# A decoder layer on one core: three turns for a chunk become four, with a new order of steps for each engine

## The diff under test

A chunk now takes four turns: l is chunk n - 3, and its last scores, values, sums, division, projection and norm follow one turn after its other attention steps. There are eleven turns, and every engine has an order of its own for the second, third, full, draining, attention and last turn. The fillers of the full turns go; those of the setup and the last turn are placed anew. Scores by query take four steps with both banks each, where they took eight with one. The additive maxima sit in two groups of 32 rows instead of 16 rows. `kT` has two buffers and takes the projection itself, where a copy stood between. The weights of the last block are transposed in turn two, into the four attention banks, where a separate block stood between turns two and three. Six parameter loads and the output bias (eight issues) go to ScalarE's queue, and the weights of the last block have a semaphore of their own.

```diff
-            turn(2, 1, None, 3)
-            between()
-            for n in range(3, CH):
-                turn(n, n - 1, n - 2, n + 1)
-            turn(CH, CH - 1, CH - 2, None)
-            turn(None, CH, CH - 1, None)
-            before_last()
-            turn(None, None, CH, None)
+            for t in range(2, CH + 4):
+                turn = (second_turn if t == 2 else third_turn if t == 3 else full_turn if t <= CH else
+                        draining_turn if t == CH + 1 else attention_turn if t == CH + 2 else last_turn)
+                turn(chunk(t), chunk(t - 1), chunk(t - 2), chunk(t - 3), chunk(t + 1))
...
+            for k in PAR_OF_SP:
+                sp.dma_start(prow[k:k + 1, :], par[k].rearrange("(a c) -> a c", a=1)).then_inc(s.par_in, 16)
             for k in range(4):
                 sp.dma_start(wn[:, W_K + k, :], att_w[k]).then_inc(s.w1_in, 16)
...
-            def scores_by_query(m, u):
+            def scores_by_query(m, t):
...
-                if u >= 2:
-                    pe.wait_ge(s.nmax, 8 * m + (u - 9))
-                t, half = divmod(u, 2)
+                if t >= 1:
+                    pe.wait_ge(s.nmax, 4 * m + (t - 4))
                 for q in range(2):
                     seq = 2 * t + q
-                    last = mm(ST[half][T * q:T * (q + 1), :], q_bf[ROWS[half], T * seq:T * (seq + 1)],
-                              Kbd[ROWS[half], :, T * seq:T * (seq + 1)])
+                    for half in range(2):
+                        last = mm(ST[half][T * q:T * (q + 1), :], q_bf[ROWS[half], T * seq:T * (seq + 1)],
+                                  Kbd[ROWS[half], :, T * seq:T * (seq + 1)])
...
-                    for j in range(NPAIR):
-                        half, jj = divmod(j, NPAIR // 2)
+                    for jj in range(NPAIR // 2):
                         at = N // 2 * q + T * jj
-                        last = mm(ST[half][:, at:at + T], selT[:, 2 * j:2 * j + 2, :].rearrange("p a t -> p (a t)"),
-                                  nmT[:, now], False, True)
+                        for half in range(2):
+                            group = slice(GROUP * half, GROUP * (half + 1))
+                            last = mm(ST[half][:, at:at + T],
+                                      selT[group, 2 * jj:2 * jj + 2, :].rearrange("p a t -> p (a t)"),
+                                      nmT[group, now], False, True)
...
             def first_turn():
                 normed1(1)
+                keep_busy(9, RB)
                 pe.wait_ge(s.setup_ready, 1)
                 key(1)
+                receptance(1)
+                weights_of_phase_1(range(1, 3))
                 value(1)
-                receptance(1)
-                weights_of_phase_1()
+                weights_of_phase_1(range(3, FFN_GROUP))
+                bias_of_context()
+                busy_between_turns(1, 24)
                 output1(1)
                 pe.wait_ge(s.setup_ready, CB_READY)
-                keep_busy(24, RB)
...
             def context_key(n):
                 act.wait_ge(s.kp_psum, n)
-                f(key_next, RC, ACT.Identity, bias=col(BK)).then_inc(s.key_next, 1)
...
+                after_last(act, s.k_bf, n)
+                if n > 2:
+                    act.wait_ge(s.st_psum, 4 * (n - 2))
+                f(kT[n % 2], RC, ACT.Identity, bias=col(BK)).then_inc(s.key_next, 1)
...
-            def maximum_score(m, u):
-                t, half = divmod(u, 2)
-                dve.wait_ge(s.sa_psum, 8 * m + (u - 7))
-                v.tensor_reduce(nm[:, t, 8 * half:8 * (half + 1)], ST[half].rearrange("p (h t) -> p h t", t=T),
-                                AX.X, ALU.max, negate=True).then_inc(s.nmax, 1)
+            def maximum_score(m, t):
+                dve.wait_ge(s.sa_psum, 4 * m + (t - 3))
+                v.tensor_reduce(nm[:, t, :].rearrange("p (g r) -> p g r", r=HR)[:, 0:MROWS // HR:GROUP // HR, :],
+                                ps[:, 6:8, :].rearrange("p g (h t) -> p g h t", t=T), AX.X, ALU.max,
+                                negate=True).then_inc(s.nmax, 1)
```

More of the change, by code:

```diff
@@ L69, in __init__ @@
         self.w_in = new("w_in")
+        self.wq_in = new("wq_in")
         self.par_in = new("par_in")
@@ L509, in transposed_x3, with early_x3, weights_of_phase_1 @@
                 last.then_inc(s.x3T_psum, 1)
[L511 to L529, removed]
+            def early_x3(m, n):
+                pe.wait_ge(s.x3max, n)
+                if n == 1:
+                    pe.wait_ge(s.x2, CH)
+                if n == 2:
+                    pe.wait_ge(s.rclip, CH)
+                if n == 3:
+                    pe.wait_ge(s.qT, CH)
+                if n == 4:
+                    pe.wait_ge(s.x1T, CH)
+                if n > 4:
+                    pe.wait_ge(s.x3T_early, n - 4)
+                transposed_x3(n, ps[:, (n - 1) % 4, :])
+            def weights_of_phase_1(groups):
+                for g in groups:
+                    if g == 1:
+                        pe.wait_ge(s.w_in, 16 * LOADS)
                     if g >= 3:
@@ L538, in weights_of_phase_1, with weights_of_phase_2 @@
                 mm(DEN[:, 0:C], onesr[:, :], bor[:, :], False, True).then_inc(s.setup_psum, 1)
-            def weights_of_phase_2():
+            def weights_of_phase_2(n, g):
                 pe.wait_ge(s.wq_steps, 6)
[L542 to L550, removed]
+                weights(g, OTHER_BANKS[g - FFN_GROUP])
             def transposes(bank, src, done):
@@ new lines, in third_turn @@
+            def third_turn(n, k, m, l, following):
+                run(output1, k)
+                run(normed1, n)
+                run(transposed_x1, m)
+                run(query, m)
+                run(key, n)
+                run(context, k)
+                run(receptance, n)
+                run(normed2, k)
+                run(scores_by_query, m, 0)
+                run(context_key, k)
+                run(scores_by_query, m, 1)
+                run(hidden2, k, 0)
+                run(scores_by_query, m, 2)
+                run(hidden2, k, 1)
+                run(hidden2, k, 2)
+                run(scores_by_query, m, 3)
+                run(hidden2, k, 3)
+                run(value, n)
+                run(maxima, m)
+                run(gate2, k)
+                run(scores, m, 0)
+                run(output2, k)
+                run(scores, m, 1)
+                run(context_value, k)
+                run(scores, m, 2)
@@ new lines, in full_turn @@
+            def full_turn(n, k, m, l, following):
+                run(values, l, 0)
+                run(values, l, 1)
+                run(output1, k)
+                run(scores, l, 3)
+                run(normed1, n)
+                run(values, l, 2)
+                run(values, l, 3)
+                run(values, l, 4)
+                run(values, l, 5)
+                run(values, l, 6)
+                run(values, l, 7)
+                run(sums, l)
+                run(key, n)
+                run(transposed_x1, m)
+                run(value, n)
+                run(query, m)
+                run(receptance, n)
@@ L762, in turn, with draining_turn @@
                 run(maxima, m)
-                if k is None:
-                    busy_in_last_turn(3)
-                run(receptance, n)
+                run(gate2, k)
                 run(scores, m, 0)
+                run(output2, k)
+                run(scores, m, 1)
+                run(context_value, k)
+                run(scores, m, 2)
+            def draining_turn(n, k, m, l, following):
+                run(values, l, 0)
+                run(output1, k)
+                run(scores, l, 3)
+                run(values, l, 1)
+                run(values, l, 2)
+                run(values, l, 3)
+                run(values, l, 4)
+                run(values, l, 5)
+                run(values, l, 6)
+                run(values, l, 7)
+                run(sums, l)
+                run(transposed_x1, m)
+                run(query, m)
+                run(context, k)
+                run(normed2, k)
+                run(scores_by_query, m, 0)
+                run(context_key, k)
+                run(scores_by_query, m, 1)
+                run(output3, l)
+                run(hidden2, k, 0)
+                run(scores_by_query, m, 2)
+                run(hidden2, k, 1)
+                run(hidden2, k, 2)
+                run(scores_by_query, m, 3)
+                run(hidden2, k, 3)
+                run(maxima, m)
@@ L795, in turn, with attention_turn @@
-                if m is None:
-                    busy_between_turns(n, 10)
-                run(transposed_x1, k)
-                run(busy_between_turns, CH if n is None else n, 0 if k is None else 3)
-                run(query, k)
+            def attention_turn(n, k, m, l, following):
+                run(values, l, 0)
+                run(values, l, 1)
+                run(values, l, 2)
+                run(values, l, 3)
```

(227 more changed lines are left out.)

342 lines of the change are left out of this document (186 added, 156 removed).

## The program it belongs to

```python
h = ln(x);  xk, xv, xr = h * tm + shift(h) * (1 - tm)           # three mixes
x2 = x + (sigmoid(xr @ Wr.T) * wkv(xk @ Wk.T, xv @ Wv.T)) @ Wo.T  # wkv: a scan over 64 steps
h = ln(x2); xk, xr = mixes of h and shift(h)
y = x2 + sigmoid(xr @ Fr.T) * (relu(xk @ Fk.T) ** 2 @ Fv.T)     # 512 hidden
x = ln(x + y)
q = x @ Wq.T + bq;  k, v = ctx @ Wk.T + bk, ctx @ Wv.T + bv     # 16 heads of 8, 64 x 64 scores
x = ln(x + softmax(q k / sqrt(8)) v @ Wo.T + bo)
xq = quantised(x)                # 16 bits, one scale, from the largest |x| of all tokens
up, gate = quantised(xq @ Wup.T), quantised(xq @ Wgate.T)       # one scale each, again over all
x = ln(x + quantised(quantised(gate * sig(gate)) * up) @ Wdown.T)
```

## Where the time went without the edit

| | |
|---|---|
| median of 3 runs | 524.13 us (523.82 to 526.57) |
| profiled execution | 526.05 us, span 524.3 us, granted clock 0.933 |
| busy: PE, DVE | 411.0 us (78%), 357.3 us (68%) |
| busy: ACT, POOL | 306.8 us (59%), 179.9 us (34%) |
| DMA queues | one queue for all transfers, 11.16 MB, 7.2% of 16 engines' span |
| chain that ended last | PE 35%, DVE 30%, ACT 15%, POOL 9%, issue 5% |

### Its profile

How to read it: one execution, slowest core, us unless ns; L and a number is a source line. 1 busy time by engine, 2 the same in 40 slices (tenths; PEclk the granted TensorE clock), 3 DMA queues, 4 the chain that set the end, 5 groups by cost and what they waited for, 6 DMA issues and landing times.

```text
span 524.3 us, 9626 instructions
## 1 busy us (share of the span) xinstructions
PE 411.0 (78%) x3759; PEld 235.4 (45%) x3759; DVE 357.3 (68%) x720; ACT 306.8 (59%) x436; POOL 179.9 (34%) x296
## 2 busy tenths in 40 slices
PE   1478969999999999999999999888899750104883
PEld 0134544474563663753754745644444310001683
DVE  5185782986976966958949852340366799799684
ACT  2142654676765865866766666443376995395472
POOL 5035245156065174273383160220100233000197
PEclk9969998999999999999999999999999995555997
DMA  2700001001010010010010100000000000000023
GB/s 81 230 1 1 0 11 42 1 11 43 1 32 23 1 32 21 1 36 18 4 42 10 33 20 11 3 20 3 1 1 0 1 0 1 0 0 0 1 61 101
DMA packets 17255, 11.77 MB, mean 22 GB/s; under 512 B 2861, under 2 KB 15162, under 8 KB 17210
## 3 DMA queue, kind: packets, MB, share of 16 engines
q1 hardware_dynamic: 17210, 11.16, 7.2%
HBM read 5.91 MB, written 2.10 MB: 15 GB/s over the span
## 4 chain that ended last, share of the span: by engine, by line
PE 35%; DVE 30%; ACT 15%; POOL 9%; issue 5%; SPq 3%; DMA 2%; POOLq 0%; DVEq 0%; ACTq 0%
PE ps L487 33%; DVE mx L1630 7%; ACT x3T_all L875 5%; ACT arena L875 4%; POOL rr L1193 3%; DVE arena L1636 3%; DVE lnst L1366 3%; DVE nm L1517 2%; DVE trio L1416 2%; ACT work L875 2%; ACT x_all L875 2%; DMA x_all<-in_x 2%; POOL n2t L1205 2%; DVE mixed L1394 2%; DVE arena L1412 2%
## 5 line engine op out<-in xcount | busy, mean ns | idle before, releaser
L875 ACT ACTIVATE arena<-ps 128x512 f32<-128x512 f32 (+4 forms) x129 | 95.8, 748 | 72.1 <-PE ps L487 66.5
L487 PE MATMUL ps<-selT,identb 128*128 128x512 bf16 x278 | 72.4, 400 | 23.9 <-DVE arena L1641 23.1
L487 PE MATMUL ps<-x3T_all,wT 128*128 128x512 f32 x160 | 76.5, 610 | 7.6 <-ACT arena L875 6.5
L1190 POOL TENSOR_TENSOR ve<-mv,power_c 128x4 f32<-128x4 f32 x40 | 10.1, 252 | 187.4 <-DVE mv L1372 187.4
L875 ACT ACTIVATE work<-arena,qi 128x1536 int16<-128x1536 f32 x32 | 48.7, 1565 | 24.5 <-DVE qi L1618 14.0
L1630 DVE TENSOR_REDUCE mx<-arena 128x1 f32<-128x1536 f32 x32 | 55.2, 1744 | 8.9 <-ACT arena L875 8.9
L1517 DVE TENSOR_REDUCE nm<-ps 128x8 bf16<-128x512 f32 x64 | 42.8, 688 | 21.4 <-PE ps L487 20.9
L487 PEld LDWEIGHTS ps<-selT,identb 128*128 128x128 bf16 x278 | 27.4, 102 | 55.8 <-issue 34.4
L487 PEld LDWEIGHTS ps<-x3T_all,wT 128*128 128x128 f32 x160 | 28.0, 189 | 42.3 <-issue 28.7
L1193 POOL TENSOR_TENSOR rr<-ve,power_c 128x4 f32<-128x4 f32 x40 | 42.6, 1066 | 0.0
L487 PE MATMUL ps<-arena,work 64*64 64x256 f32 x512 | 35.0, 389 | 3.9 <-ACT arena L875 3.1
(11 more groups left out here) (150 smaller groups left out, 791.5 us busy)
## 6 DMA issues: line engine op xcount, KB each, us to landing
work<-in_ctx SPq DMA_DIRECT2D x8, 256.0 KB, 3.0
arena<-work SPq DMA_DIRECT2D x64, 32.0 KB, 1.8
arena<-k_bf SPq DMA_DIRECT2D x64, 16.0 KB
out_dram<-x_tok SPq DMA_DIRECT2D x4, 256.0 KB, 2.3
out_dram<-n2t SPq DMA_DIRECT2D x4, 256.0 KB, 2.3
x_all<-in_x SPq DMA_DIRECT2D x1, 256.0 KB, 2.9
arena<-in_L_attn_f_kw SPq DMA_DIRECT2D x1, 256.0 KB, 3.0
arena<-in_L_attn_f_vw SPq DMA_DIRECT2D x1, 256.0 KB, 3.0
```

The source lines that it names most:

```text
L487: return pe.matmul(o, lhsT, rhs, start=start, stop=stop, skip_group_check=True)
L875: return nc.scalar.activation(o, i, func, bias=bias, scale=scale)
```

## On the chip

Run time went down by 10.7%.

The changed kernel takes 468.99 us (467.83 to 471.19), the one before 524.31 us in the same comparison: a ratio of 0.893 (95% interval 0.889 to 0.897). The forecast of 488 us had the direction; its range, 470 to 510 us, begins 1 us above the measured time.

What follows compares the result with a forecast made beforehand. One chunk's attention done in series was taken to fill each 37.06 us turn; six turns give -24 us, the start about -10, the end about 18 less 20: together about -36, so 488 us, range 470 to 510.

Steps and rivals of the forecast that it cites:

- -24 us for six full turns: Turns of 37.06 us, once attention is split and fillers leave: about 33 us each, some 4 us less in each of six.
- -10 for the start: Before the loop: spreading 9.15 us of fillers and transposes, and a second block of weights, into the turns gives about -10 us.
- -2 for the end: Last turns: one extra turn of values and a norm costs about 18 us; two attention turns before it return about 20.
- attention done in series: Full turn: one chunk's scores, exponentials, values, division, projection and norm, then the next scores, fill 37.06 us; no engine's work does.
- a stretch of 5.91 us of matmuls: On the full turn's chain of waits before the change: said to hold fillers, going by the order of steps.
- The floor of TensorE: Full turn: TensorE's necessary work is 35.95 - 3.3 = about 32.6 us, so a turn was expected near it, at 33 us.

## Afterwards

### Why the prediction was right in direction and short in size

The main cause of the gain is order: the steps of one chunk that waited in front of ready work of another were moved behind it, by one place at the start and by a whole turn in the loop, where this also let the fillers go (matmuls that feed nothing). It shows in two places of nearly the same size. The marks are the starts of the first scan of the time mix on VectorE, a step that each chunk has once. Before chunk 3's scan the changed kernel is 33.6 us ahead, and from there to chunk 8's scan it gains another 27.6 us; the end takes 3.7 us back. With the new start alone and the old orders from turn two on, the kernel took 501.0 us, against 525.0 for the kernel before beside it; with all of the change it took 469.0.

The forecast added up -24 us for six full turns, -10 for the start and -2 for the end, -36 in all; the span fell by 57.5. The step that failed is the term for the start: -10 us was forecast before chunk 3's scan, and the runs showed -33.6. From chunk 3's scan to chunk 8's lie five turn lengths, for which the forecast had -20 against -27.6; for the end it had -2 against +3.7. Of the sixth turn's -4 a part lies on each side, which is small beside the miss at the start.

**The full turns: the mechanism right, the gain too small.** The forecast said that attention done in series filled the turn, that the work of no engine did, and that a turn would fall from 37.06 to 33 us; it fell to 31.83. Of these 5.23 us the wider score steps and key buffers gave 0.66, the order of four turns 2.09 and leaving out the fillers 2.48. That taking out the fillers doesn't do it alone is shown: with only the fillers taken out of the old turns, the kernel became slower, 533.7 us against 525.0. TensorE then waited beside each third norm (the one behind the attention), and its granted clock fell to 0.50. In the new turns the clock stays at 1.00 without fillers, and putting the thirteen back costs 2.48 us a turn and 12.5 us in all. So the fillers are a cost only in the new turns, where TensorE is on the chain; in the old ones they paid for themselves. (The old order with four-step scores and without fillers wasn't run.)

Two things in this part of the forecast were not earned. It did not ask what the fillers were for: that the clock would hold without them was nowhere argued, and was luck. And it read fillers into a stretch of 5.91 us of matmuls on the chain of the kernel before, from 164.73 us on. TensorE's timeline has none there: its eighteen matmuls are ten of the scores by query (from `q_bf`) and eight of products with weights (from `wT`), in turns, and these are the first and the last lines of it:

```profile
164.66 0.40 PE L487 MATMUL ps<-arena,q_bf 64*64 64x512 bf16 x2
164.99 1.13 PE L487 MATMUL ps<-work,wT 128*128 128x512 f32 x2
...
169.16 1.12 PE L487 MATMUL ps<-mixed,wT 128*128 128x512 f32 x2
170.22 0.40 PE L487 MATMUL ps<-arena,q_bf 64*64 64x512 bf16 x2
```

**The floor of TensorE: wrong.** The forecast took 35.95 - 3.3 = 32.6 us of TensorE as work that has to be done in a turn. The turn is now shorter than that, with TensorE busy 30.31 us. The four-step scores issue matmuls of both halves of the channels beside each other, and these overlap: before, a pair took 0.40 us and a step had one; now four take 0.41 us, and the next instruction starts 0.34 us behind them where it started 0.33 us behind the pair. The timelines of TensorE, before and after:

```profile
161.37 0.40 PE L487 MATMUL ps<-arena,q_bf 64*64 64x512 bf16 x2
```

```profile
131.11 0.41 PE L486 MATMUL ps<-arena,q_bf 64*64 64x512 bf16 x4 [0.34 <-issue]
```

That is 8 x 0.40 = 3.2 us a turn down to 4 x 0.41 = 1.6 us. The matmuls that add the maxima to the scores (64 a turn, of 64 columns) fall from 2.6 to 1.6 us of busy time (count, busy us, mean ns, idle before; before and after):

```profile
L487 PE MATMUL ps<-arena,selT 128*128 128x64 bf16 x64 | 2.6, 194 | 0.0
```

```profile
L486 PE MATMUL ps<-arena,selT 32*128 32x64 bf16 x64 | 1.6, 189 | 0.0
```

That they overlap likewise, now that each half has 32 rows of its own, is likely and wasn't tried apart. Fillers and these two make 3.3 + 1.6 + 1.0 = 5.9 us, close to the 5.64 us that TensorE's busy time lost. The Trainium skill, "TensorE: Matmul & The Clock Gate", Part 3, states that small matmuls at different positions of the array run concurrently; these rows agree. How many of the 31.83 us the overlap is worth wasn't measured by itself: with the old order, score steps and key buffers together gave 0.66 us a turn.

**The start: the term that was mis-sized.** The forecast gave it -10 us, from 9.15 us of fillers on the chain and a block of weights between turns two and three. The measured sum up to chunk 3's scan is -33.6 us, in three parts.

- To the first scan, -12.6 us. Before, VectorE waited 7.22 us for the load of all other tokens, because chunk 2's statistics stood ahead of chunk 1's scan in its order. With that one step put back into the changed kernel it took 478.4 us, 9.4 more. With all parameter loads on one queue again it took 473.1 us, 4.1 more; the first scan then began 4.10 us later. The Trainium skill, "DMA: Bandwidth & Descriptors", section "Issuing engines are not separate DMA queues", says that starting transfers from several engines saves only the time that the sequencer takes to start them, which is usually small beside the transfer. The kind agrees with this trace: in the kernel before, the eight issues that moved take 0.24 to 0.82 us each and stand in the row from 5.88 to 10.19 us, 4.3 us together. The size is not small here: the last of them took 1.45 us from its issue to its landing in the run with one queue.
- From the first scan to the second, -6.9 us: here lie the fillers that the forecast named. What they are worth wasn't tried apart.
- From the second to the third, -14.1 us. Of these only 5.4 us came with the new start and the old orders from turn two on. There VectorE waited 7.12 us for chunk 1's scores, and chunk 3's scan began 10.0 us behind the first of them. The other 8.7 us came with the new orders, which put chunk 3's scan before chunk 1's scores and the last block's weights into turn two; the two weren't tried apart, but the weights took TensorE only 1.15 us in the run with the old orders. The forecast saw only the block of weights here.

The wait for the load was on the chain of the kernel before (start us, us, what), a transfer that ends at 26.1 us:

```profile
15.77 10.34 DMA x_all<-in_x
```

The forecast followed the fillers behind it, which begin at 31.63 us, and passed it over.

**The end: small, as forecast, but the other way.** One turn more for 18 us, 20 us back from the two attention turns: -2 us was forecast, and +3.7 us measured from chunk 8's scan on. No run shows the 18 or the 20 apart. In the attention turn TensorE's clock is no longer whole, which it was before. The window before, and then two of the changed kernel (the granted clock is the third column from the end):

```profile
283.80:378.00 94.20, 84.56 (x1119) 51.15 (x1117) 41.22 (x98) 47.60 (x76) 22.44 (x42) 1.00 0.05 13
```

```profile
282.00:296.00 14.00, 8.85 (x58) 5.37 (x61) 7.17 (x14) 4.25 (x8) 2.59 (x5) 0.82 0.06 19
296.00:310.00 14.00, 12.90 (x263) 7.34 (x260) 0.69 (x1) 8.11 (x14) 0.82 (x2) 0.82 0.01 2
```

TensorE is busy 8.85 of 14 us in the first of these, and the order of this turn has no fillers. Whether fillers here would bring the 3.7 us back wasn't tried.

### What to carry to other kernels

In a pipeline of chunks, read each engine's order for a step of a later chunk that waits ahead of ready work of an earlier one; moving that one step may be worth more than any instruction saved. A filler that holds TensorE's clock was a cost here only once TensorE was on the chain: take it out after the waits are gone, not in order to remove them. Compare two versions by the start times of a step that each chunk has once; shares of the whole span hide in which stretch the time went.

### What the runs showed of the hardware that was not expected

Four 64-row matmuls of 512 columns, on the two halves of the rows and of the outputs, took 0.41 us together where two took 0.40 us.

GpSimd's steps of a full turn took 21.48 us in the changed kernel, against 17.01 us for the same steps before. The normalisation of 128 x 128 values for the second norm went from 447 to 718 ns on average (the fifth in the window after belongs to the next turn):

```profile
L1205 POOL TENSOR_SCALAR n2t<-work,negm,rr 128x128 f32<-128x128 f32 x4 | 1.7, 447 | 0.2 <-POOL rr L1193 0.2
```

```profile
L1418 POOL TENSOR_SCALAR n2t<-work,negm,rr 128x128 f32<-128x128 f32 x5 | 3.5, 718 | 0.4 <-POOL rr L1406 0.4
```

The instructions and shapes are the same and only what runs beside them is not; which neighbour slows them wasn't isolated. The four are on the chain of the new turn, at 3.10 us where they took 1.73 us before: an engine that looked idle enough (34% busy) became part of what holds the turn.
